# Expert combination weights copied to 64 partitions by DMA from DRAM instead of by TensorE products

**Trace summary.** One profiled execution on the slowest core, in us unless ns is written; L12 is line 12 of the kernel. 1 busy time (PEld: TensorE's weight loads), 2 busy tenths in 40 slices (PEclk: granted clock), 3 DMA queues, 4 the chain that ended last, 5 costly groups with the idle time before them and its releaser, 6 DMA issues. The chain is left out here.

```text
span 1232.8 us, 33917 instructions
## 1 busy us (share of the span) xinstructions
PE 1118.7 (91%) x14724; PEld 655.5 (53%) x14724; DVE 685.2 (56%) x1307; ACT 558.4 (45%) x916; POOL 333.0 (27%) x233
## 2 busy tenths in 40 slices
PE   4559977999989899998989999898999999899998
PEld 2117732774457544774457644675447744575554
DVE  5873377627765377446765277554766376502522
ACT  2107510753346542663436543564327633465443
POOL 4502300323215122142313232051323223001433
PEclk9859975999989999899999999999999999999999
DMA  5941340133004220044002330043101340000000
GB/s 118 276 131 34 116 137 11 33 123 123 1 20 139 75 64 1 21 140 129 9 20 85 95 98 1 21 139 106 33 19 33 117 130 1 11 3 10 1 9 10
DMA packets 67700, 81.43 MB, mean 66 GB/s; under 512 B 17712, under 2 KB 62640, under 8 KB 63024
## 3 DMA queue, kind: packets, MB, share of 16 engines
q1 hardware_dynamic: 67552, 79.25, 21.5%
HBM read 44.50 MB, written 34.73 MB: 64 GB/s over the span
## 5 line engine op out<-in xcount | busy, mean ns | idle before, releaser
L569 ACT ACTIVATE probs<-ps 128x512 f32<-128x512 f32 x512 | 292.9, 597 | 168.0 <-PE ps L1116 140.0
L812 DVE TENSOR_REDUCE col_max<-ps 128x2 bf16<-128x1024 f32 x256 | 302.3, 1226 | 113.8 <-PE ps L1088 113.2
L473 POOL TENSOR_TENSOR probs<-probs,spread 128x512 f32<-128x512 f32 x128 | 163.7, 1279 | 521.5 <-DVE probs L827 482.6
L1116 PE MATMUL ps<-qrel,rel 128*128 128x32 bf16 x5120 | 210.5, 194 | 0.0
L587 ACT ACTIVATE probs<-ps 128x512 f32<-128x512 f32 x136 | 81.3, 598 | 246.3 <-PE ps L1178 246.2
L1116 PEld LDWEIGHTS ps<-qrel,rel 128*128 128x128 bf16 x5120 | 181.3, 102 | 0.0
L1132 PE MATMUL ps<-probs,v_ones 128*32 128x256 f32 x2048 | 158.6, 390 | 2.5 <-ACT probs L569 1.5
L1109 PE MATMUL ps<-qst,kst 128*128 128x64 bf16 x2560 | 134.8, 198 | 22.9 <-DMA qst<-max_rows_by_slot 20.7
L1211 PE MATMUL ps<-probs,wd 128*128 128x512 f32 x272 | 149.5, 638 | 0.0
L1109 PEld LDWEIGHTS ps<-qst,kst 128*128 128x128 bf16 x2560 | 102.3, 101 | 83.5 <-issue 50.8
L1077 PE MATMUL ps<-k_pc,content_op 64*128 64x512 bf16 x512 | 96.4, 428 | 44.7 <-DVE col_max L812 29.8
(11 more groups left out here) (162 smaller groups left out, 1199.4 us busy)
## 6 DMA issues: line engine op xcount, KB each, us to landing
qrel<-q_rows SPq DMA_DIRECT2D x32, 384.0 KB
qst<-q_rows SPq DMA_DIRECT2D x16, 384.0 KB
kst<-k_rows SPq DMA_DIRECT2D x16, 384.0 KB
kst_far<-k_rows SPq DMA_DIRECT2D x16, 384.0 KB
q_rows<-q_pc SPq DMA_DIRECT2D x8, 384.0 KB, 3.1
k_rows<-k_pc SPq DMA_DIRECT2D x8, 384.0 KB, 2.6
q_rows<-q_even SPq DMA_DIRECT2D x8, 384.0 KB, 3.4
q_rows<-q_odd SPq DMA_DIRECT2D x8, 384.0 KB, 4.1
```

Source lines behind the costliest of these rows:

```text
L473: pool.tensor_tensor(inner[:, n % NINNER, :], gated[:, n % NGATED, :], spread[:, n % NSPREAD, :], ALU.mult).then_inc(inner_done, 1)
L569: act.activation(probs[:, u % 2, :, q0:q0 + QG], bank[n % NT].rearrange("p (h q) -> p h q", q=QG), ACT.Exp, scale=SCORE_SCALE).then_inc(ex ...
L812: dve.tensor_reduce(col_max[:, :, u], ps[:, pair:pair + 2, :], AX_X, ALU.max).then_inc(group_maxima, 1)
L1116: last = pe.matmul(by_query[:, :, j:j + 2], rel[:, t0:t0 + P], qrel[:, :, q0:q0 + 2], start=False, stop=(j == QG - 2), skip_group_check=True)
```

**Starting point.**

| | us |
|---|---|
| median of 3 runs | 1232.82 |
| the profiled execution: its own time / its span | 1234.57 / 1232.8 |
| TensorE busy | 1118.7 (91%) |
| VectorE busy | 685.2 (56%) |
| ScalarE busy | 558.4 (45%), of it copies of spread weights 75.1 (128 of 586 ns) |
| GpSimd busy | 333.0 (27%) |
| one stage `after_attend` with experts, 1000 to 1040 us: TensorE busy | 39.60 of 40, granted clock 1.00 |
| a 256 KB load of x from issue to landing | 2.7 |
| the ten stack loads (384 KB each) of one batch, 986 to 1010 us | 147 to 180 GB/s |

**Computes.**

```python
combine = (one_hot(tki, E) * tkw[..., None]).sum(1)      # [token, expert], 8 of 32 are not zero
g = silu(einsum('th,eih->tei', h, w_gate))
u = einsum('th,eih->tei', h, w_up)
routed = einsum('tei,ehi->th', g * u * combine[:, :, None], w_down)
shared = silu(h @ sh_gate.T) * (h @ sh_up.T) @ sh_down.T
```

**Patch.** The routing weights are transposed in full precision to 32 rows of 512 (`combine_t`), stored to DRAM (64 KB) and read back by SyncE, two DMAs a block, each of which writes one row to 64 partitions (128 KB). The target is a ring of four blocks instead of two. The two spreading products, the ScalarE copy, four of the five VectorE steps that made three bfloat16 parts, and TensorE's waits for the shared PSUM bank go. The stack loads of the next batch and the spread loads alternate in SyncE's order. To make room, the values' weight tile holds 9 columns a head instead of 32; a product still reads 32 columns, and the rows above the ninth are not read afterwards.

```diff
@@ constants
-NSPREAD = 2
+NSPREAD = 4
 ONE = 1
-
-PREP_LINKS, OUT_LINKS, ROUTE_LINKS = 18, 5, 21
-PART_LINKS = (4, 3, 3, 2, 5, 4)
+VP = 9
+
+PREP_LINKS, OUT_LINKS, ROUTE_LINKS = 18, 5, 17
+PART_LINKS = (4, 3, 3, 2, 5, 0)
@@ buffers
-        sel32 = sb("sel32", [3 * E, E])
-        sel = sb("sel", [3 * E, E], BF16)
...
-        v_ones = sb("v_ones", [P, KB, H, 32])
+        v_ones = sb("v_ones", [P, KB, VP * (H - 1) + 32])
+        v_heads = v_ones[:, :, 0:VP * H].rearrange("p n (h m) -> p n h m", m=VP)
...
-        combine_t = sb("combine_t", [3 * E, S], BF16)
+        combine_t = sb("combine_t", [E, S])
...
-        combine_pc = sb("combine_pc", [P, KB, 3, E], BF16)
...
+        combine_dram = nc.dram_tensor("combine_rows", [E, S], F32, kind="Internal").ap()
...
-        spread_mm, spread_copied = sem("spread_mm"), sem("spread_copied")
+        combine_stored = sem("combine_stored")
+        spread_in = [sem(f"spread_in_{n}") for n in range(NSPREAD)]
@@ SyncE: the loads of the attention stacks, each followed by one spread load
-            def load_stacks(b):
+            def load_stacks(b, fed=None):
...
+                def spread_next(i):
+                    if fed is not None:
+                        load_spread(fed, NSPREAD + i)
 
                 for s in range(2):
...
                     sp.dma_start(qst[rows, s].rearrange("p a q -> p (a q)"), rows_of(q_dram[0], s)
                                  ).then_inc(stacks_in, 16)
+                    spread_next(5 * s)
...
+                if fed is not None:
+                    for n in range(NSPREAD + N_STACK, BLK):
+                        load_spread(fed, n)
...
+            def store_combine(f):
+                sp.wait_ge(combine_t_done, f + 1)
+                if f > 0:
+                    sp.nop(nofuse=True)
+                    sp.wait_ge(inner_done, ONE + BLK * f)
+                sp.dma_start(combine_dram, combine_t[:]).then_inc(combine_stored, 16)
+                sp.wait_ge(combine_stored, 16 * (f + 1))
+
+            def load_spread(f, n):
+                if BLK * f + n >= NSPREAD:
+                    sp.wait_ge(inner_done, ONE + BLK * f + n - NSPREAD + 1)
+                for e in range(2):
+                    sp.dma_start(spread[I * e:I * (e + 1), n % NSPREAD, :],
+                                 combine_dram[2 * n + e].partition_broadcast(I)).then_inc(spread_in[n % NSPREAD], 16)
...
-            def one_batch(b):
+            def first_spreads(f):
+                store_combine(f)
+                for n in range(NSPREAD):
+                    load_spread(f, n)
+
+            def one_batch(b, fed=None):
                 sp.wait_ge(handed_over, ONE + b + 1)
                 sp.nop(nofuse=True)
                 load_x(b + 1)
                 store_pieces(b + 1)
+                if fed is not None:
+                    first_spreads(fed)
                 load_for_output(b)
-                load_stacks(b + 1)
+                load_stacks(b + 1, fed)
                 load_maxima(b + 1)
...
             for t in range(1, B - 1):
-                one_batch(t)
+                one_batch(t, t - 1)
                 store_out(t - 1)
+            first_spreads(B - 2)
             load_for_output(B - 1)
+            for n in range(NSPREAD, BLK):
+                load_spread(B - 2, n)
+            first_spreads(B - 1)
             store_out(B - 2)
+            for n in range(NSPREAD, BLK):
+                load_spread(B - 1, n)
             store_out(B - 1)
@@ GpSimd
             def weigh_block(f, n):
-                pool.wait_ge(spread_copied, BLK * f + n + 1)
+                pool.wait_ge(spread_in[n % NSPREAD], 32 * ((BLK * f + n) // NSPREAD + 1))
@@ ScalarE
             def copy_combine(b, at):
+                if b > 0:
+                    act.wait_ge(combine_stored, 16 * b)
                 act.wait_ge(combine_turned, b + 1)
-                act.copy(combine_t[:], bank[at].bitcast(BF16)[0:3 * E, 0:S]).then_inc(combine_t_done, 1)
+                act.copy(combine_t[:], bank[at][0:E, :]).then_inc(combine_t_done, 1)
...
-            def copy_spread(f, n):
-                if n >= NSPREAD:
-                    act.wait_ge(inner_done, ONE + BLK * f + n - NSPREAD + 1)
-                act.wait_ge(spread_mm, BLK * f + n + 1)
-                act.copy(spread[:, n % NSPREAD, :], bank[TAIL_BANK]).then_inc(spread_copied, 1)
@@ VectorE, the last part of the routing
-                    link(dve.tensor_scalar(combine[:], combine[:], 2.5, None, ALU.mult))
-                    link(dve.tensor_copy(combine_pc[:, :, 0, :], combine[:]))
-                    link(dve.tensor_tensor(combine_rest[:], combine[:], combine_pc[:, :, 0, :], ALU.subtract))
-                    link(dve.tensor_copy(combine_pc[:, :, 1, :], combine_rest[:]))
-                    dve.tensor_tensor(combine_pc[:, :, 2, :], combine_rest[:], combine_pc[:, :, 1, :],
-                                      ALU.subtract).then_inc(combine_done, 1)
+                    dve.tensor_scalar(combine[:], combine[:], 2.5, None, ALU.mult).then_inc(combine_done, 1)
@@ TensorE
-                                         v_ones[:, kb, 4 * c + j, :], probs[:, u % 2, 4 * c + j, :],
+                                         v_ones[:, kb, VP * (4 * c + j):VP * (4 * c + j) + 32], probs[:, u % 2, 4 * c + j, :],
...
-                turn(lambda n: bank[at].bitcast(BF16)[0:3 * E, P * n:P * (n + 1)],
-                     lambda n: combine_pc[:, n, :, :].rearrange("p s e -> p (s e)"),
-                     identb[:]).then_inc(combine_turned, 1)
+                turn(lambda n: bank[at][0:E, P * n:P * (n + 1)], lambda n: combine[:, n, :],
+                     ident[:]).then_inc(combine_turned, 1)
...
-            def spread_block(f, n, reader, count):
-                pe.wait_ge(reader, count)
-                pe.nop(nofuse=True)
-                if n >= 1:
-                    pe.wait_ge(spread_copied, BLK * f + n)
-                    pe.nop(nofuse=True)
-                for e in range(2):
-                    last = pe.matmul(bank[TAIL_BANK][I * e:I * (e + 1), :],
-                                     sel[:, 2 * n + e:2 * n + e + 1].broadcast_to([3 * E, I]), combine_t[:],
-                                     start=True, stop=True, tile_position=(0, I * e), skip_group_check=True)
-                last.then_inc(spread_mm, 1)
...
-                def bank_free(h):
-                    spreads = min((h + 1) // 3 - FIRST_BLOCK, BLK)
-                    if feed and spreads > 0:
-                        pe.nop(nofuse=True)
-                        pe.wait_ge(spread_copied, BLK * (b - 1) + spreads)
-                        pe.nop(nofuse=True)
```

More of the change, by code:

```diff
@@ L182, in build @@
         combine = weight
-        combine_rest = expert_left
-        combine_pc = sb("combine_pc", [P, KB, 3, E], BF16)
         weight_sum = sb("weight_sum", [P, KB])
@@ L274, in build @@
             (w_router[:], a["w_router"]),
-            (b_router[:], a["b_router"].partition_broadcast(P)), (sel32[:], a["sel"]),
+            (b_router[:], a["b_router"].partition_broadcast(P)),
         ]
@@ L372, in load_stacks @@
                                  ).then_inc(stacks_in, 16)
+                    spread_next(5 * s)
                     sp.dma_start(kst[rows].rearrange("p a q -> p (a q)"), rows_of(k_dram[0], s)
                                  ).then_inc(stacks_in, 16)
+                    spread_next(5 * s + 1)
                     sp.dma_start(kst_far[rows].rearrange("p a q -> p (a q)"), rows_of(k_dram[1], s)
                                  ).then_inc(stacks_in, 16)
+                    spread_next(5 * s + 2)
                     for t in range(2):
@@ L379, in load_stacks @@
                                      rows_of(q_dram[1 + s], t)).then_inc(stacks_in, 16)
+                        spread_next(5 * s + 3 + t)
+                if fed is not None:
+                    for n in range(NSPREAD + N_STACK, BLK):
+                        load_spread(fed, n)
             def load_maxima(b):
@@ L628, in after_attend @@
                         gate_block(b - 1, n)
-                    if feed and 0 <= n < BLK:
-                        copy_spread(b - 1, n)
                     steps(3 * k + 2)
@@ L639, in feed_last @@
                     gate_block(f, n)
-                    if n < BLK:
-                        copy_spread(f, n)
                 scale_output(f)
@@ L665, in _ @@
             dve.wait_ge(vec_set, 1)
-            dve.memset(v_ones[:, :, :, HD:HD + 1], 1.0).then_inc(vec_set, 1)
+            dve.memset(v_heads[:, :, :, HD:HD + 1], 1.0).then_inc(vec_set, 1)
             dve.memset(group_sum[:, :, G:G + 4], BIG).then_inc(vec_set, 1)
@@ L761, in prepare @@
                     dve.tensor_copy(rel_lead[:], rel_lead32).then_inc(rel_lead_ready, 1)
-                    dve.tensor_copy(sel[:], sel32[:]).then_inc(consts_ready, 1)
                 dve.wait_ge(q_pieces_done, b + 1)
@@ L803, in hand_over @@
                 dve.wait_ge(pv_done, ONE + NU * b)
```

(14 more changed lines are left out.)

**Forecast.** The prediction took TensorE to set the pace where the change acts. It summed 43.5 + 5.4 - 2 - 1 - 4 = 42 us saved, so 1191 us, with a range of 1179 to 1208 in 8 cases of 10.

**After the run.** Run time went down by 4.2%.

| | before | changed |
|---|---|---|
| median, us | 1233.62 (1227.81 to 1234.84, 4 runs) | 1180.59 (1178.03 to 1182.49, 4 runs) |
| profiled execution: its time / its span | 1234.57 / 1232.8 | 1179.80 / 1178.0 |
| TensorE busy | 1118.7 | 1049.5 |
| ScalarE busy | 558.4 | 485.2 |
| moved by DMA | 81.43 MB | 115.44 MB |

The ratio to the kernel before is 0.9578, with a 95% interval of 0.9541 to 0.9614: 53 us faster.

A forecast was written before the change was run, and what follows sets the result against it.

The forecast's parts named there:

- What sets the pace: Expert stages: TensorE is the limit; VectorE has 3.04 us of work in a 4.07 us slot, which shrinks to about 3.73.
- The size of the products: TensorE's path: the two spreading products hold 0.34 us a block; 8 batches x 16 blocks save 43.5 us.
- The slots that give back less: Expert slots: about 1 us returns as waits for SiLU, and 4 us is allowed where VectorE is already behind.
- The waits for the shared bank: TensorE: the transposes' waits for the copy of the spread weights out of the shared bank go, saving 5.4 us.
- The loads: DMA beside the stack loads: 256 KB more a slot fits into 3.7 us; tenth stack load still around slot 9 of 18.
- The way to a slower kernel that it named: Spread loads: reading one DRAM row 64 times at a third rate starves GpSimd, near 1300 us; chance of slower 0.05.
- The start of the last stage: Before the last stage: the weights' store and load through DRAM are exposed once, making the first weighing about 2 us late.

**Why the prediction was right in direction and wrong in two of its terms.**

The main cause of the measured 53 us is that TensorE no longer makes the two spreading products of each of 128 expert blocks. With those products alone left out of the kernel before, everything else kept, it took 1176.3 us against 1234.8; with two unread products of the same shape put back into the changed kernel it took 1239.6 us.

- **What sets the pace.** The prediction said that TensorE does, in every stage with experts, and that VectorE's 3.04 us a slot leave room. This held: a slot of the six `after_attend` stages with experts and leading scores went from 4.07 to 3.55 us, TensorE's waits in such a stage stayed near 4.4 us in all, and ScalarE's 73 us less of work gave nothing that is seen.
- **The size of the products: the term that failed.** It took 0.34 us a block from the chain of waits, 43.5 us in all. A block of the last stage became 0.52 us shorter, 128 of them 66.6 us. The chain books a product from its start to the next one's start, so what the pair costs its successor stands in the successor's row: the down product took 1.06 us behind the pair and 0.86 us behind an up product. A second unread pair behind the first added 0.21 us a block and left the down product at 1.06; a single unread product on the whole array with the same 512 columns, in place of the pair, cost 0.23 us and left it at 0.86. So the pair was 0.21 us of columns and 0.31 us paid once, for going over to column halves and back or for the smaller weights that go with them. The Trainium skill, TensorEngine Tiling (Array Packing), Key Properties, says that changing the tiling mode (not just the tile) drains TensorE. The traces of the last stage agree with that, with 0.11 us in the pair's row and 0.20 us in its successor's. That it is the drain, and not the smaller weights (96 rows, 64 columns, one repeated column), was not tried apart.
- **The slots that give back less.** Sixteen slots at 0.52 us would be 8.3 us a stage. With the products alone left out, each of the six stages with leading scores gave 7.5, the last `after_attend`, where TensorE's wait for gate times up on VectorE grew from 1.4 to 3.2 us, gave 5.7, and the last stage 7.6. That is 8 us less than 66.6. The prediction allowed 5 us in all (4 for slots in which VectorE is behind, 1 for waits for SiLU).
- **The waits for the shared bank.** It counted 5.4 us. Where the unread pair stood in the changed kernel, its seven `after_attend` stages with experts were together 5.2 us shorter than the old ones (0.7 in each of six, 1.0 in the last `after_attend`), so the term was right beside the products. But leaving out the products had already taken 2 us of these waits, and the rest of the change added only 3.3 us to it (0.4 in each of six stages, 0.9 in the last `after_attend`).
- **The loads.** It said that 256 KB a slot beside the stacks would fit. They did: 34 MB more were moved, a spread load landed 3.2 us after its issue by the median, and GpSimd waited for none in the changed kernel's trace. The tenth stack load went out 41 us into a stage of 72, and TensorE's wait for the last load ahead of `attend` stayed at 20 us in all. The way to a slower kernel that it named, slow reading of one row 64 times, did not come.
- **The start of the last stage: the other term that failed.** It put 2 us for the weights' trip to DRAM and back. It looked at the data and not at SyncE's order. The store of the previous output stood behind the weights' store, its completion and eight issues of about 0.6 us each, VectorE waited for that store, and TensorE stood still for 7.2 us. In all the stage began 8.2 us too late for its shorter blocks: it took 50.8 us, and 42.6 us in the old kernel without its products. With the output's store moved ahead of the eight loads it took 43.6 us and the kernel 1174.9 us. Most of the 0.9 us left is SyncE's wait for the weights' store ahead of the output's; GpSimd did wait 0.9 us for the weights, but off the chain.

The errors went against each other. 128 x 0.52 = 66.6 us in place of 43.5 is 23 us more. The late start took 6 us more than allowed for, the slots 3 us more, and the bank's waits gave 2 us less. That makes 42 + 23 - 11 = 54 us. The stages with experts show 53.7 us in the two traces (47.7 + 6.6 - 0.6), and the medians 53. The forecast of 1191 us was 10 us too slow. That the measured 1180.6 us still lies inside the stated 1179 to 1208 is partly luck: the late start hid 6 to 7 us of the mis-sized products, and with the output's store moved the same change took 1174.9 us. The first `after_attend` moved the traces by another 4.6 us in favour of the changed kernel, by its clock; how much of that is in the medians is not shown.

**What to carry to other kernels.**

The cost of a product that changes TensorE's tiling is read from start to start over a whole period with and without it, and where no such pair of periods exists, the row of the product behind it is compared with the same product elsewhere: here that would have shown 1.06 against 0.86 us (the down products at the end of a batch, which have no spreading products ahead of them) before anything was changed. The chain's row of the product itself, 0.34 us, was not its price. Whoever moves work to a DMA queue should write down what else that queue's issuer has to do at the ends of the pipeline, in its order, and who waits for it. A store that frees a buffer goes ahead of loads that are not yet needed: here that was worth 7.2 us of the last stage.

**What the runs showed of the hardware that was not expected.**

Issuing a spread load (one row of 2 KB to 64 partitions) kept SyncE for 0.59 us by the median, up to 1.56 us; eight in a row took 4.92 us, a little longer than two blocks on TensorE (2.26 us each).

While TensorE stood still for 7.2 us, its granted clock fell to half (1.2 GHz), and behind the pause products took 0.43 us on the chain instead of 0.23 until 1138.4 us. By stretches of the changed kernel (us; busy time of each engine, then granted clock, share of the DMA engines, GB/s):

```profile
1118.00:1127.00 9.00, 7.70 (x30) 4.33 (x28) 2.41 (x4) 2.35 (x4) 1.31 (x1) 1.00 0.09 19
1127.00:1134.00 7.00, 0.03 (x1) 0.00 (x0) 0.90 (x3) 0.60 (x1) 0.00 (x0) 0.86 0.54 173
1134.00:1138.40 4.40, 4.15 (x10) 3.21 (x11) 0.88 (x2) 0.60 (x1) 2.56 (x2) 0.50 0.16 54
1138.40:1174.00 35.60, 34.76 (x122) 22.34 (x121) 10.38 (x15) 9.08 (x15) 18.11 (x14) 0.99 0.27 82
```

So this stall cost more than its length: 4.4 us at half clock did about 2.2 us of work. With the output's store moved ahead the pause was 1.6 us and the clock stayed at 1.00 (1127 to 1134 us of that trace).

The first `after_attend`, the same TensorE work in all seven kernels, took 52.9 to 57.5 us, with a granted clock of 0.86 in the shortest and 0.62 in the longest. 4.6 us of the difference between the traces before and after come from there. They do not follow the change: with the unread pair in the changed kernel it took 57.3 us, with two pairs 53.2.
